# Reordered first loads, a first convolution by column quarters, and a moved average product in a one-core convolution chain

## The chip, the core and the metric

The kernel runs on one core of one Trainium2 chip. The metric is the device time of one execution in microseconds. A profile is one further execution, recorded by the hardware profiler; its engines are PE (TensorE matmul), PEld (its weight loads), DVE (VectorE), ACT (ScalarE), POOL (GpSimd) and SP (SyncE, which here only issues DMAs).

## The reference, cut to what matters

The input x is one image of 256 channels by 32 x 32 points, in fp32. Four layers follow one another, each with a residual:

```
# layer 0: masked grouped convolutions
o = relu(gconv1x1(x * m, w1)) * m        # 4 groups, 256 -> 64 channels
o = relu(gconv3x3(o, w2)) * m            # 64 -> 64
z = relu(gconv1x1(o, w3) + x)            # 64 -> 256
# layer 1: norm over the whole image, rank-8 projection
mu, var = mean(z), var(z)
y1 = Wd @ ((z - mu) * rsqrt(var + eps));  v = z + 0.3 * Wd.T @ y1
# layer 2: attention over the 1024 points, batch norm, residual
# layer 3: Taylor kernel attention, group norm, residual
```

The change touches layer 0, up to the second convolution, and the norm of layer 1. Layers 2 and 3 are left as they are.

## The kernel before

The image lies in SBUF as two tiles of 128 channels (k = 0, 1) by 1024 points; the host puts the even rows of the image in the first half of the columns (h = 0) and the odd rows in the second (h = 1). Every engine has its own list of instructions, in the order of the code, and the engines meet by semaphores alone; there is no planner. Each engine works through its list strictly in order, so an instruction that waits holds back all that stand behind it on that engine.

*Loads.* SP issues x in two loads of 128 rows of 4 KB (line 322), then pack_b, and the weights of layers 2 and 3. ACT issues pack_a (line 444): w1, the mask, w2 and w3, packed side by side, 1216 bytes a row.

*Constants.* When pack_a is there, DVE puts the two halves of w1 into a zeroed block layout (lines 643 and 644). ACT rounds w2 (line 450) and expands the mask (lines 451 and 454). DVE spreads the rounded w2 into blocks (lines 615 to 626, three instructions, the third of them line 622), takes the rest w2 - rounded w2 and spreads two blocks of that.

*First convolution, line 940.* PE opens with nine matmuls on zeros (line 931, `keep_warm`), waits for w1 and then forms, for k = 0 and 1 and both halves h, a product of 512 columns. The two halves go to two halves of the partitions of one PSUM bank, so an fp32 pair runs side by side. PE then puts a copy of x into the bank of the third convolution by an identity matrix (line 946).

*Mask and relu.* DVE multiplies by the mask (line 661) and applies relu and mask (line 664), for the first half of the rows and then the second. ACT and POOL write a copy shifted by a row (lines 461 and 379); the same is later done for the low part of the values.

*Second convolution, line 951.* Twelve products of 256 columns on the two halves of the rows, six on the shifted copy, and six on the low part. The third convolution (line 983) and the residual follow; ACT, DVE and POOL make z and its rounded part z_h from them, DVE collects the statistics of z (line 692) and POOL makes z_l = z - z_h for half of the tiles (line 396).

*The norm of layer 1.* DVE joins the statistics (line 707) and forms var + mean^2 per partition (line 710). On PE, behind 18 products of the projections of layer 2, stand the eight passes of y1 (line 1035), and behind them the product that averages over the partitions (line 1042). DVE forms the variance (lines 713 to 718) and then z_l of the third tile (line 719), POOL raises it to the power -1/2 (line 399), DVE forms the shift (lines 722 and 725), then z_l of the fourth tile and the joined weights ews (line 730). ACT applies scale and shift to y1 (line 498) and rounds it, DVE takes the low part, and PE closes the projections with line 1012.

Of the kernel before, what the change touches and what calls it, by code (L numbers as in the profile page):

```python
# [10 lines left out]
P = 128  # L11
# [27 lines left out]
A_W1, A_MASK, A_W2 = 0, KT * OC, KT * OC + MC * MC  # L39
# [6 lines left out]
WARM_START, WARM_CONV1, WARM_GRAM, WARM_BN, WARM_Z3 = 9, 1, 3, 5, 6  # L46


def build(nc, x, pack_a, pack_b, w2t, wz2t, w3t, wz3t, out):
# [6 lines left out]
    with ctx:  # L56
# [36 lines left out]
        w1bd = sb("w1bd", [P, KT * 96])  # L93
# [14 lines left out]
        z_mv = sb("z_mv", [P, 2])  # L108
        z_gl = sb("z_gl", [P, 2])
# [85 lines left out]
        def bank(b):  # L195
            return ps[:, b, :]
# [5 lines left out]
        CONV1, CONV2, CONV3 = 0, 1, 2  # L202
# [14 lines left out]
        w1c = pa[:, A_W1:A_W1 + KT * OC].rearrange("p (k o) -> p k o", k=KT)  # L217
# [8 lines left out]
        def ms(m):  # L226
            return slice(m * P, (m + 1) * P)

# [7 lines left out]
        def as32(ap):  # L236
# [3 lines left out]
        x_in = [sem(f"x_in{k}") for k in range(KT)]  # L240
# [4 lines left out]
        w1_zero, w1_ready, w2ch_ready, w2cl_ready, w2bdh_ready, w2bdl_ready, w3_ready = (  # L245
            sem(s) for s in ("w1_zero", "w1_ready", "w2ch_ready", "w2cl_ready", "w2bdh_ready", "w2bdl_ready", "w3_ready"))
# [196 lines left out]
        def _(act):  # L443
            act.dma_start(pa[:, :], pack_a).then_inc(pa_in, 16)
# [48 lines left out]
            nc.scalar.copy(ew_h[:, :], ew[:, :]).then_inc(ewh_ready, 1)  # L493
            nc.scalar.activation(ew_lo[:, :], ew[:, :], ACT.Identity, scale=sel_l[:, 0:1]).then_inc(ewlo_ready, 1)
# [117 lines left out]
        def _(dve):  # L612
# [17 lines left out]
            nc.vector.memset(w1bd[:, :], 0.0).then_inc(w1_zero, 1)  # L630
# [9 lines left out]
            w1v = w1bd[:, :].rearrange("p (k s) -> p k s", k=KT)  # L640
            dve.wait_ge(w1_zero, 1)
# [15 lines left out]
            dve.wait_ge(conv1_done, 2)  # L657
            dve.wait_ge(pad_zero, 4)
            inner = slice(1, SIDE + 1)
            for n, r in enumerate(CONV2_ROWS):  # L660
                nc.vector.tensor_tensor(c1m[:, r], bank(CONV1).rearrange("p (r c) -> p r c", c=SIDE)[:, r], m_rows[:, r],
                                        ALU.mult).then_inc(c1m_done, 1)
# [41 lines left out]
            for i in STATS_ORDER:  # L704
                stats(i)
            dve.wait_ge(zst_done, 2 * KT)
            nc.vector.bn_aggr(z_mv[:, :], z_st[:, :, :].rearrange("p i s -> p (i s)")).then_inc(zmv_done, 1)
            dve.wait_ge(zmv_done, 1)
# [4 lines left out]
            nc.vector.tensor_copy(z_gl[:, :], ps[:, ZAVG_BANK, 0:2]).then_inc(zgl_done, 1)  # L713
            dve.wait_ge(zgl_done, 1)
            nc.vector.scalar_tensor_tensor(out=z_nv[:, :], in0=z_gl[:, 0:1], scalar=z_gl[:, 0:1], in1=z_gl[:, 1:2],
# [3 lines left out]
            z_low(2)  # L719

# [4 lines left out]
            nc.vector.tensor_scalar(y1_b[:, :], wsum[:, :], z_nm[:, 0:1], None, ALU.mult).then_inc(y1b_done, 1)  # L725
            z_low(3)
# [199 lines left out]
        def _(pe):  # L926
# [9 lines left out]
            pe.wait_ge(w1_ready, 2)  # L936
            for k in range(KT):
                pe.wait_ge(x_in[k], 16)
                for h in range(2):
                    i = mm(ps[h * MID:(h + 1) * MID, CONV1, :], w1bd[:, k * MID:(k + 1) * MID], x_sb[:, k, hs(h)],  # L940
                           start=(k == 0), stop=(k == KT - 1))
                    if k == KT - 1:
                        i.then_inc(conv1_done, 1)
# [11 lines left out]
            pe.wait_ge(w2bdh_ready, 3)  # L955
# [74 lines left out]

            for i in range(2 * KT):
                pe.wait_ge(z_ready[i], 1)
# [5 lines left out]

            pe.wait_ge(const_ready, N_CONST)
            pe.wait_ge(e_ready, 1)  # L1040
            pe.wait_ge(zq_done, 1)
            mm(ps[:, ZAVG_BANK, 0:2], mean_w[:, :], z_mv[:, :], start=True, stop=True).then_inc(zavg_done, 1)
# [265 lines left out]
```

## Time and profile before

| | us |
|---|---|
| median of 3 runs | 93.32 (92.88 to 93.4) |
| profiled execution, its own time | 92.96 |
| its span, first to last instruction | 90.9 |
| PE busy in the span | 81.5 (90%) |
| DVE busy | 67.0 (74%) |
| ACT busy | 51.5 (57%) |
| POOL busy | 32.2 (35%) |

The span is shorter than the time of its execution by what lies before the first and behind the last instruction. A busy share is an average over all stages and says nothing on where the engine waited. The end of a matmul is modelled and includes its way through the array, so two neighbours overlap in the trace; the distance of their starts is what each occupies.

### The profile page before, as it was taken

The numbers are of one execution on the slowest core, as the hardware profiler recorded it, in microseconds if no ns is written. First come the engines' busy times: TensorE is split into PE (matmuls) and PEld (weight loads), VectorE is DVE, ScalarE is ACT, GpSimd is POOL, SyncE is SP. The second block draws the span as 40 slices with busy tenths as digits, with TensorE's granted clock in tenths as the row PEclk, the third lists the DMA queues.
The fourth block names the chain that finished last, engine by engine and source line by source line (L and its number), as shares of the span: only waits on it lengthen the run. The fifth ranks groups of instructions, "written<-read, shape, count | busy, mean of one in ns | idle before, by whom it ended". The sixth has DMA issues, their size and how long they took to land.

```text
span 90.9 us, 1337 instructions
## 1 busy us (share of the span) xinstructions
PE 81.5 (90%) x448; PEld 62.5 (69%) x450; DVE 67.0 (74%) x156; ACT 51.5 (57%) x96; POOL 32.2 (35%) x48
## 2 busy tenths in 40 slices
PE   3979999999986998999999999999998999999500
PEld 1323877683745886889898999999956888478300
DVE  5669965995587882999295759876699979695840
ACT  4153252991066839997794949810028537796630
POOL 6911373895304403911969552200040000001250
PEclk9999999999999999999999999999999999999997
DMA  1898000000000000000000000000000000000183
GB/s 20 337 398 310 0 0 0 0 0 0 0 4 0 7 0 0 0 0 0 7 4 0 0 0 0 0 0 7 0 0 0 0 0 0 0 0 0 48 288 130
DMA packets 2278, 3.54 MB, mean 39 GB/s; under 512 B 224, under 2 KB 1760, under 8 KB 2272
## 3 DMA queue, kind: packets, MB, share of 16 engines
q1 hardware_dynamic: 2128, 3.31, 10.1%
q10 hardware_dynamic: 144, 0.16, 0.6%
q8 instruction: 3, 0.05, 0.2%
q14 instruction: 3, 0.02, 0.1%
HBM read 2.42 MB, written 1.05 MB: 38 GB/s over the span
## 4 chain that ended last, share of the span: by engine, by line
PE 63%; DVE 10%; issue 6%; POOL 6%; ACT 5%; DMA 5%; ACTq 0%; DVEq 0%; POOLq 0%
PE ps L1126 13%; PE ps L1205 10%; PE ps L1108 8%; PE ps L1093 7%; PE ps L951 5%; DMA pa<-in_pack_a 5%; PE ps L1085 4%; POOL z_l L396 3%; PE ps L1251 2%; PE ps L940 2%; DVE bn_st L796 2%; PE ps L1012 2%; PE ps L931 2%; PE ps L1244 2%; DVE nmx L747 1%
## 5 line engine op out<-in xcount | busy, mean ns | idle before, releaser
L747 DVE TENSOR_REDUCE nmx<-ps 128x1 f32<-128x1024 f32 x8 | 9.8, 1222 | 5.6 <-PE ps L1093 5.6
L522 ACT CAST et_h<-ps 128x512 fp32r<-128x512 f32 x16 | 8.6, 589 | 3.5 <-PE ps L1108 2.9
L628 DVE TENSOR_TENSOR et_l<-ps,et_h 128x512 fp32r<-128x512 f32 x16 | 10.2, 681 | 0.4 <-ACT et_h L522 0.4
L516 ACT ACTIVATE ex<-ps,nmx 128x1024 f32<-128x1024 f32 x8 | 9.1, 1132 | 1.7 <-DVE nmx L747 1.7
L931 PE MATMUL ps<-warm 128*128 128x512 bf16 x22 | 7.1, 464 | 1.5 <-POOL warm L342 1.4
L1108 PE MATMUL ps<-ident,ex 128*128 128x128 f32 x64 | 8.4, 274 | 0.0
L1108 PEld LDWEIGHTS ps<-ident,ex 128*128 128x128 f32 x64 | 7.3, 140 | 1.0 <-issue 0.2
L422 POOL TENSOR_TENSOR v<-x_sb,z 128x512 f32<-128x512 f32 x4 | 5.2, 1303 | 5.1 <-ACT x_sb L528 5.0
L1085 PE MATMUL ps<-p_h,t_h 128*128 128x512 f32 x16 | 6.6, 414 | 0.3 <-ACT ex L516 0.3
L1093 PE MATMUL ps<-p_l,t_h 128*128 128x512 f32 x16 | 6.3, 395 | 0.0
L1093 PE MATMUL ps<-p_h,t_l 128*128 128x512 f32 x16 | 6.3, 393 | 0.0
L931 PEld LDWEIGHTS ps<-warm 128*128 128x128 bf16 x24 | 2.7, 118 | 4.5 <-issue 2.2
L414 POOL TENSOR_SCALAR ex<-ex,rinv 128x1024 f32<-128x1024 f32 x4 | 4.5, 1127 | 3.5 <-DVE rinv L767 3.5
L434 POOL TENSOR_TENSOR gn_rs<-gn_ve,mhalf 128x1 f32<-128x1 f32 x1 | 0.5, 547 | 14.5 <-DVE gn_ve L907 14.5
L1126 PE MATMUL ps<-et_l,g_h 128*128 128x256 f32 x32 | 5.1, 287 | 0.0
L993 PE MATMUL ps<-z_h,w_h 128*128 128x512 f32 x12 | 5.1, 422 | 0.0
L994 PE MATMUL ps<-z_h,w_l 128*128 128x512 f32 x12 | 4.7, 392 | 0.0
L1205 PE MATMUL ps<-z_h,w_h 128*128 128x256 f32 (+1 forms) x16 | 4.2, 346 | 0.4 <-ACT z_h L568 0.4
L1126 PE MATMUL ps<-et_h,g_h 128*128 128x256 f32 x32 | 4.6, 284 | 0.0
L428 POOL TENSOR_TENSOR bn_rs<-bn_ve,mhalf 128x1 f32<-128x1 f32 x2 | 1.1, 552 | 9.7 <-DVE bn_ve L809 9.7
L1126 PEld LDWEIGHTS ps<-et_l,g_h 128*128 128x128 f32 x32 | 4.4, 189 | 0.1
L1126 PE MATMUL ps<-et_h,g_l 128*128 128x256 f32 x32 | 4.5, 282 | 0.0
(202 smaller groups left out, 208.0 us busy)
## 6 DMA issues: line engine op xcount, KB each, us to landing
x_sb<-in_x SPq DMA_DIRECT2D x2, 512.0 KB, 4.6
out<-z SPq DMA_DIRECT2D x4, 128.0 KB, 2.0
out<-z SPq DMA_DIRECT2D x2, 256.0 KB, 2.5
w2t_sb<-in_w2t SPq DMA_DIRECT2D x1, 384.0 KB, 5.6
w3t_sb<-in_w3t SPq DMA_DIRECT2D x1, 384.0 KB, 5.9
pb<-in_pack_b SPq DMA_DIRECT2D x1, 164.0 KB, 5.0
pa<-in_pack_a ACTq DMA_DIRECT2D x1, 152.0 KB, 4.3
wz_sb<-in_wz2t SPq DMA_DIRECT2D x1, 128.0 KB, 5.5
```

Source lines behind the costliest of these rows:

```text
L422: nc.gpsimd.tensor_tensor(v[:, m, hs(h)], v0[:, m, hs(h)], z[:, m, hs(h)], ALU.add).then_inc(v_ready, 1)
L516: nc.scalar.activation(ex[:, i % 2, :], pair(SCORE[i]), ACT.Exp, bias=nmx[:, i:i + 1], accum_out=rsum[:, i:i + 1]).then_inc(ex_done, 1)
L522: nc.scalar.copy(et_h[:, b * HT:(b + 1) * HT, ms(i)], bank(TRANS + b).rearrange("p (j n) -> p j n", j=HT)).then_inc(eth_ready, 1)
L628: return nc.vector.tensor_tensor(dst, src, as32(high), ALU.subtract)
L747: nc.vector.tensor_reduce(nmx[:, i:i + 1], pair(SCORE[i]), axis=AX.X, op=ALU.max, negate=True).then_inc(mx_done, 1)
L931: mm(bank(b), warm[:, 0:P], warm[:, :], start=True, stop=True)
L993: mm(bank(b[h]), w2_h[:, k, cols], z_h[:, k, hs(h)], start=(k == 0), stop=False)
L1085: mm(b, t2_h[:, ms(i)], p2_h[:, hs(h)], start=True, stop=False)
L1093: j = mm(b, tpart[:, ms(i)], ppart[:, hs(h)], start=False, stop=(n == 1))
L1108: k = nc.tensor.transpose(ps[:, TRANS + b, ms(j)], ex[:, i % 2, ms(b * HT + j)], ident[:, :])
L1126: i = mm(ps[:, WSUM[q], qs(q % 2)], gpart[:, j, :], epart[:, j, qs(q)], start=(s == 0), stop=(s == W_PRODUCTS - 1), skip_group_check=True)
L1205: i = mm(ps[:, L3_BANKS[h][q], c.start - h * HALF:c.stop - h * HALF], w[:, k, (GCOL, PCOL, TCOL)[q]], xp[:, k, c], start=(n == 0 and k == ...
```

## The change

SP loads pack_a first, and then three quarters of x; ACT loads the first quarter. A quarter is one tile k and one half c of the columns of both halves h, so each row of it is two pieces of 1 KB. The first convolution runs per quarter pair c into two PSUM banks, its w1 arriving in block layout in pack_a (1600 bytes a row), and the zeroing and the two copies on DVE are gone. The identity product is cut into two, one of which stands between the two parts of the second convolution. The opening has six matmuls on zeros instead of nine, and the single one behind the identity product is gone. DVE's third block of w2 moves behind the first half of mask and relu. On ACT the shifted copy stands ahead of the rounding of the weights of layer 2. In the norm, ACT squares the mean (line 710 on DVE is gone), PE forms the average ahead of y1, in two products instead of one, DVE reads the second average straight from PSUM, and z_l of the third tile stands behind the shift.

```diff
-WARM_START, WARM_CONV1, WARM_GRAM, WARM_BN, WARM_Z3 = 9, 1, 3, 5, 6
+WARM_START, WARM_GRAM, WARM_BN, WARM_Z3 = 6, 3, 5, 6
...
-        CONV1, CONV2, CONV3 = 0, 1, 2
+        CONV1, CONV2, CONV3 = (0, 6), 1, 2
...
+        def quarter_of_halves(ap, c):
+            return ap.rearrange("p (h c n) -> p h c n", h=2, c=2)[:, :, c]
...
-            for k in range(KT):
-                sp.dma_start(x_sb[:, k, :], x[ms(k), :]).then_inc(x_in[k], 16)
+            sp.dma_start(pa[:, :], pack_a).then_inc(pa_in, 16)
+            for k, c in ((1, 0), (0, 1), (1, 1)):
+                sp.dma_start(quarter_of_halves(x_sb[:, k, :], c), quarter_of_halves(x[ms(k), :], c)).then_inc(x_in[KT * c + k], 16)
...
-            act.dma_start(pa[:, :], pack_a).then_inc(pa_in, 16)
+            act.dma_start(quarter_of_halves(x_sb[:, 0, :], 0), quarter_of_halves(x[ms(0), :], 0)).then_inc(x_in[0], 16)
...
+            act.wait_ge(pad_zero, 4)
+            shifted(c1_h, c1h_ready, 2, c1h2_ready)
             act.wait_ge(w2t_in, 16)
             nc.scalar.copy(w2_h[:, :, :], w2t_sb[:, :, :]).then_inc(w2h_ready, 1)
-            act.wait_ge(pad_zero, 4)
-            shifted(c1_h, c1h_ready, 2, c1h2_ready)
...
             nc.scalar.copy(ew_h[:, :], ew[:, :]).then_inc(ewh_ready, 1)
+            act.wait_ge(zmv_done, 1)
+            nc.scalar.activation(z_mv[:, 2:3], z_mv[:, 0:1], ACT.Square).then_inc(zq_done, 1)
...
-            nc.vector.memset(w1bd[:, :], 0.0).then_inc(w1_zero, 1)
...
-            nc.vector.tensor_copy(w1v[0:MID, :, 0:OC], w1c[0:MID]).then_inc(w1_ready, 1)
-            nc.vector.tensor_copy(w1v[MID:P, :, OC:2 * OC], w1c[MID:P]).then_inc(w1_ready, 1)
...
-            for i in expand(w2bd_h, w2c_h[:, :]):
-                i.then_inc(w2bdh_ready, 1)
+            high_blocks = expand(w2bd_h, w2c_h[:, :])
+            for _ in range(2):
+                next(high_blocks).then_inc(w2bdh_ready, 1)
...
-            dve.wait_ge(conv1_done, 2)
...
+                dve.wait_ge(conv1_done, 2 * (n + 1))
...
+                if n == 0:
+                    next(high_blocks).then_inc(w2bdh_ready, 1)
...
-            nc.vector.scalar_tensor_tensor(out=z_mv[:, 1:2], in0=z_mv[:, 0:1], scalar=z_mv[:, 0:1], in1=z_mv[:, 1:2],
-                                           op0=ALU.mult, op1=ALU.add).then_inc(zq_done, 1)
...
             nc.vector.tensor_scalar(z_ve[:, :], z_nv[:, :], -1.0, L1_EPS, ALU.mult, ALU.add).then_inc(zve_done, 1)
-            z_low(2)
-
             dve.wait_ge(zrs_done, 1)
...
             nc.vector.tensor_scalar(y1_b[:, :], wsum[:, :], z_nm[:, 0:1], None, ALU.mult).then_inc(y1b_done, 1)
+            z_low(2)
             z_low(3)
...
-            pe.wait_ge(w1_ready, 2)
...
+            pe.wait_ge(pa_in, 16)
+            def conv1(c):
+                for k in range(KT):
+                    pe.wait_ge(x_in[KT * c + k], 16)
+                    for h in range(2):
+                        i = mm(ps[h * MID:(h + 1) * MID, CONV1[c], 0:HALF // 2], w1bd[:, k * MID:(k + 1) * MID], x_sb[:, k, qs(2 * h + c)],
+                               start=(k == 0), stop=(k == KT - 1))
...
+            conv1(0)
             pe.wait_ge(id_ready, 1)
-            mm(bank(CONV3), ident[:, :], x_sb[:, 0, hs(0)], start=True, stop=False, skip_group_check=True)
-            keep_warm(WARM_CONV1, WARM_BANK[0])
+            residual(0)
+            conv1(1)
...
                 conv2(w2bd_l, 0, c1_h, r)
+                if n == 0:
+                    residual(1)
+            pe.wait_ge(w2bdh_ready, 3)
...
+            pe.wait_ge(const_ready, N_CONST)
+            pe.wait_ge(e_ready, 1)
+            pe.wait_ge(zq_done, 1)
+            mm(ps[:, ZAVG_BANK, 0:2], mean_w[:, :], z_mv[:, 0:2], start=True, stop=True)
+            mm(ps[:, ZAVG_BANK, 1:2], mean_w[:, :], z_mv[:, 2:3], start=False, stop=True, skip_group_check=True).then_inc(zavg_done, 1)
+
             for i in range(2 * KT):
                 pe.wait_ge(z_ready[i], 1)
...
-            mm(ps[:, ZAVG_BANK, 0:2], mean_w[:, :], z_mv[:, :], start=True, stop=True).then_inc(zavg_done, 1)
```

## Rows read from the trace of the kernel before

**Rows 1.** Chain that ended last, in order of time: start us, us, what.

```profile
0.79 4.34 DMA pa<-in_pack_a
...
5.67 1.94 PE ps L940 x8
...
8.88 4.76 PE ps L951 x24
...
19.11 2.55 POOL z_l L396 x2
```

**Rows 2.** Line 322, the two loads of x: issue ns and first and last start us, landing.

```profile
L322 SPq DMA_DIRECT2D x_sb<-in_x x2: 372/399/426, 0.8 to 1.2; - x2
...
DMA to landing us min/median/max: 4.1/4.6/5.0
```

**Rows 3.** Timeline of the norm: start us, us, what, [idle before <-releaser].

```profile
20.48 1.20 DVE L710 SCALAR_TENSOR_TENSOR z_mv<-z_mv 128x1 f32<-128x1 f32 x1
...
21.13 1.94 PE L1035 MATMUL ps<-z,wdt 128*64 128x512 f32 x8
...
23.00 0.38 PE L1042 MATMUL ps<-z_mv,mean_w 128*128 128x2 f32 x2
...
23.24 0.48 PE L993 MATMUL ps<-z_h,w_h 128*128 128x512 f32 x1
...
24.10 0.97 POOL L399 TENSOR_TENSOR z_rs<-z_ve,mhalf 128x1 f32<-128x1 f32 x1 [2.43 <-DVE z_ve L718]
...
24.71 1.29 PE L999 MATMUL ps<-z_l,w_h 128*128 128x512 f32 x5
...
25.48 0.68 DVE L628 TENSOR_TENSOR z_l<-z,z_h 128x512 fp32r<-128x512 f32 x1
...
26.08 0.88 DVE L730 SCALAR_TENSOR_TENSOR ews<-ew_h,sel_h,ew_lo 128x640 fp32r<-128x640 f32 x1
...
27.95 0.70 PE L1012 MATMUL ps<-y1s,ews 128*128 128x512 f32 x2 [0.77 <-DVE y1s L628]
```

**Rows 4.** Windows: stretch, length, five engines' busy, PEclk, DMA share, GB/s.

```profile
4.00:4.50 0.50, 0.50 (x3) 0.21 (x2) 0.00 (x0) 0.00 (x0) 0.50 (x1) 1.00 1.09 425
...
7.50:8.00 0.50, 0.50 (x3) 0.30 (x2) 0.49 (x2) 0.20 (x1) 0.00 (x0) 1.00 1.05 363
```

**Rows 5.** Timeline of the start, DVE.

```profile
5.64 0.63 DVE L618 TENSOR_TENSOR w2bd_h<-w2c_h,bm 128x192 fp32r<-128x192 f32 x2
...
6.19 0.55 DVE L622 TENSOR_TENSOR w2bd_h<-w2c_h,bm8s 128x384 fp32r<-128x384 f32 x1
...
6.65 0.30 DVE L628 TENSOR_TENSOR w2c_l<-pa,w2c_h 128x144 fp32r<-128x144 f32 x1
...
7.73 0.42 DVE L661 TENSOR_TENSOR ex<-ps,m_full 128x256 f32<-128x256 f32 x1
...
8.99 0.43 DVE L664 SCALAR_TENSOR_TENSOR et_h<-ex,m_full 128x256 fp32r<-128x256 f32 x1
```

**Rows 6.** Timeline of the start: PE's opening and identity, POOL's shifted copy.

```profile
1.37 3.68 PE L931 MATMUL ps<-warm 128*128 128x512 bf16 x9 [1.37 <-POOL warm L342]
...
7.53 1.13 PE L946 MATMUL ps<-x_sb,ident 128*128 128x512 f32 x2
...
9.61 0.76 POOL L379 TENSOR_SCALAR et_h<-et_h 64x510 fp32r<-64x510 f32 x1 [2.37 <-DVE et_h L664]
```

**Rows 7.** Line 428, a power of one column; line 447, ACT's opening.

```profile
L428 POOL TENSOR_TENSOR bn_rs<-bn_ve,mhalf x2: 552/552/552, 66.7 to 67.6; 128x1 f32<-128x1 f32 x2
...
L447 ACT ACT_TABLE_LOAD   x1: 1283/1283/1283, 1.2 to 1.2; - x1
L447 ACT ACTIVATE table_load<-warm x1: 203/203/203, 2.5 to 2.5; 128x1 f32<-128x1 bf16 x1
```

**Rows 8.** Timeline: five later matmuls on zeros.

```profile
78.11 1.24 PE L931 MATMUL ps<-warm 128*128 128x512 bf16 x5
```

**Rows 9.** DMA issues of the page: size, us to landing.

```profile
out<-z SPq DMA_DIRECT2D x2, 256.0 KB, 2.5
```

More of the change, by code:

```diff
@@ L107, in build @@
         z_st = sb("z_st", [P, 2 * KT, 6])
-        z_mv = sb("z_mv", [P, 2])
-        z_gl = sb("z_gl", [P, 2])
+        z_mv = sb("z_mv", [P, 3])
+        z_gl = sb("z_gl", [P, 1])
         z_nv = sb("z_nv", [P, 1])
@@ L214, in build @@
         WARM_BANK = (5, 1, 3)
-        w1c = pa[:, A_W1:A_W1 + KT * OC].rearrange("p (k o) -> p k o", k=KT)
+        w1bd = pa[:, A_W1:A_MASK]
         maskc = pa[:, A_MASK:A_MASK + MC * MC]
@@ L237, in as32 @@
             return ap.bitcast(f32)
-        x_in = [sem(f"x_in{k}") for k in range(KT)]
+        x_in = [sem(f"x_in{i}") for i in range(2 * KT)]
         pa_in, pb_in, w2t_in, wz2_in, w3t_in, wz3_in = (
@@ L244, in build @@
             sem(s) for s in ("warm_zero", "mask_step", "id_ready", "bm_ready", "bms_ready", "const_ready"))
-        w1_zero, w1_ready, w2ch_ready, w2cl_ready, w2bdh_ready, w2bdl_ready, w3_ready = (
-            sem(s) for s in ("w1_zero", "w1_ready", "w2ch_ready", "w2cl_ready", "w2bdh_ready", "w2bdl_ready", "w3_ready"))
+        w2ch_ready, w2cl_ready, w2bdh_ready, w2bdl_ready, w3_ready = (
+            sem(s) for s in ("w2ch_ready", "w2cl_ready", "w2bdh_ready", "w2bdl_ready", "w3_ready"))
         w2h_ready, w2l_ready, w3h_ready, w3l_ready = (sem(s) for s in ("w2h_ready", "w2l_ready", "w3h_ready", "w3l_ready"))
@@ L706, in _ @@
             dve.wait_ge(zst_done, 2 * KT)
-            nc.vector.bn_aggr(z_mv[:, :], z_st[:, :, :].rearrange("p i s -> p (i s)")).then_inc(zmv_done, 1)
-            dve.wait_ge(zmv_done, 1)
-            nc.vector.scalar_tensor_tensor(out=z_mv[:, 1:2], in0=z_mv[:, 0:1], scalar=z_mv[:, 0:1], in1=z_mv[:, 1:2],
-                                           op0=ALU.mult, op1=ALU.add).then_inc(zq_done, 1)
+            nc.vector.bn_aggr(z_mv[:, 0:2], z_st[:, :, :].rearrange("p i s -> p (i s)")).then_inc(zmv_done, 1)
             dve.wait_ge(zavg_done, 1)
-            nc.vector.tensor_copy(z_gl[:, :], ps[:, ZAVG_BANK, 0:2]).then_inc(zgl_done, 1)
+            nc.vector.tensor_copy(z_gl[:, :], ps[:, ZAVG_BANK, 0:1]).then_inc(zgl_done, 1)
             dve.wait_ge(zgl_done, 1)
-            nc.vector.scalar_tensor_tensor(out=z_nv[:, :], in0=z_gl[:, 0:1], scalar=z_gl[:, 0:1], in1=z_gl[:, 1:2],
+            nc.vector.scalar_tensor_tensor(out=z_nv[:, :], in0=z_gl[:, 0:1], scalar=z_gl[:, 0:1], in1=ps[:, ZAVG_BANK, 1:2],
                                            op0=ALU.mult, op1=ALU.subtract).then_inc(znv_done, 1)
@@ L934, in _, with residual @@
             keep_warm(WARM_START, WARM_BANK[0])
-            pe.wait_ge(w1_ready, 2)
[L937 to L943, printed above, removed]
+            pe.wait_ge(pa_in, 16)
[5 more added lines that the diff above has]
+                               start=(k == 0), stop=(k == KT - 1))
+                        if k == KT - 1:
+                            i.then_inc(conv1_done, 1)
+            def residual(c):
+                mm(ps[:, CONV3, qs(c)], ident[:, :], x_sb[:, 0, qs(c)], start=(c == 0), stop=False, skip_group_check=True)
+            conv1(0)
             pe.wait_ge(id_ready, 1)
-            mm(bank(CONV3), ident[:, :], x_sb[:, 0, hs(0)], start=True, stop=False, skip_group_check=True)
-            keep_warm(WARM_CONV1, WARM_BANK[0])
+            residual(0)
+            conv1(1)
             def conv2(w, b, c, rs=slice(0, ROWS), start=False, stop=False):
@@ L953, in conv2 @@
                 return i
-            pe.wait_ge(w2bdh_ready, 3)
+            pe.wait_ge(w2bdh_ready, 2)
             pe.wait_ge(w2bdl_ready, 2)
@@ L1273 @@
     w1 = arr(L0_conv_w1).reshape(G, OC, MID).transpose(0, 2, 1).reshape(KT, P, OC).transpose(1, 0, 2).reshape(P, KT * OC)
+    w1bd = np.zeros((2, MID, KT, MID), w1.dtype)
+    for k in range(KT):
+        for b in range(2):
+            o = OC * (2 * k + b)
+            w1bd[b, :, k, o:o + OC] = w1.reshape(2, MID, KT, OC)[b, :, k]
+    w1bd = w1bd.reshape(P, KT * MID)
     w2 = arr(L0_conv_w2).reshape(G, OC, OC, TAP, TAP).transpose(0, 2, 3, 4, 1).reshape(MID, TAP, TAP * OC)
@@ L1279 @@
     mask = np.repeat(arr(L0_conv_mask).reshape(G, MC * MC), OC, axis=0)
-    pack_a = np.concatenate([w1, twice(mask), w2, twice(w3)], axis=1)
+    pack_a = np.concatenate([w1bd, twice(mask), w2, twice(w3)], axis=1)
     wd = arr(L1_conv_W_down)
```

10 lines of the change are left out of this document (2 added, 8 removed).

## The prediction

> **What bounds the kernel now.** I read the shares of busy time first, and set them aside: PE is busy for 90% of the span, but that is a mean over stages, and this change works in the first 28 us alone. So I went to the chain of waits, and there to its first third. It begins with the landing of pack_a, 0.79 to 5.13 us; then the first convolution, 5.67 to 7.61, and the second, 8.88 to 13.64 [rows 1]. The reader is to see that the start is a chain of loads and of short DVE steps with PE waiting, not a lack of PE speed. The views of the loads show why: the second load of x is issued at 1.2 and lands 5.0 later, at 6.2 [rows 2], so even without pack_a's wait PE could not finish before 6.2 and two more products. Third comes the timeline of the norm: from 21.13, when the projections are through, to 27.95, when the closing products begin, PE idles between the pieces and at its end waits 0.77 for DVE [rows 3]. From there the chain is PE's own to the end of the attention, and nothing in it is tied to an absolute time; what is won before 27.95 arrives at the end.
>
> **Part A, loads to second convolution.** All times are from the span's start.
>
> *Loads.* The new kernel moves x and pack_a with 49 KB more (128 rows of 384 bytes) and x in pieces of 1 KB instead of 4 KB. In a stretch where x's long rows moved the rate was 425 GB/s, in one where rows of 1 to 1.5 KB moved it was 363 [rows 4]. x's 1.05 MB take 2.47 us at the one and 2.89 at the other: 0.42 more; 49 KB are 0.13. The last quarter then lands at 6.2 + 0.55 = 6.75. Bounds: not before 6.2, since more bytes go the same way in the same order; at the late end each load pays its time alone, priced with the rivals (10.8). I take 6.75, as the row at 363 is of loads in flight together, just as these are. pack_a and the first two quarters are 0.73 MB; pack_a and the first x tile, 0.68 MB, have landed at 5.13 [rows 1]. So the first pair is there at about 5.4 (0.13 for bytes, 0.15 for pieces). pack_a goes first on SP and shares the engines with ACT's quarter: in its own 205 KB and as much of the quarter, 0.35 MB less than those 0.68 have to move, so some 0.85 us before those two landed, 4.9 and 5.13: 4.05 to 4.3, and I take 4.15; at worst it lands with its pair, at 5.4.
>
> *DVE.* The blocks of w2 begin at 5.64, 0.51 behind pack_a, and the first mask product at 7.73; the third block, 6.19 to 6.65, is moved out [rows 5]. The two copies of w1 go, but ACT's rounding of w2 fills most of their 0.51; I take 0.4. So DVE is ready 0.4 + 2.09 - 0.46 = 2.03 behind pack_a, at 6.2. The first convolution's first quarter pair is done earlier: eight passes of 512 columns took 1.94 [rows 1], so a last pair of products with 256 columns is through 0.65 after its data, at 6.05. Mask, relu and the moved block take 0.42 + 0.43 + 0.46 and two short gaps, 1.4, to 7.6. The second quarter pair is there at 6.75 + 0.65 = 7.4 and hidden behind that by 0.2. Mask and relu of the second half end 0.88 later, at 8.5, where before they end at 9.42 [rows 5]: 0.9 won. With pack_a 0.3 earlier the loads would end it, at 8.3; with it at 5.4 it is 9.7, nothing won.
>
> *PE and the rest.* PE comes from the second quarter pair at 7.3. The first six passes of the second convolution take 0.8 (24 passes of 256 and 512 columns in 4.76 [rows 1], 0.13 for 256), to 8.1; half of the identity, 0.57 [rows 6], to 8.7, where nothing else waits; six more passes to 9.5. POOL's shifted copy, which ends 0.95 behind relu [rows 5, 6], is there at 9.45, so PE goes on at 9.5 where it was 10.4. From here on the order and the instructions are the old ones, 0.9 earlier. ACT's shifted copy no longer stands behind the rounding of layer 2's weights; in the trace POOL's copy is the last of the two, so I count it at nothing, as I do the rounding that moves back: POOL and PE use it after 12 us only. The removed zeroing on DVE lies before pack_a and is free. If the identity had no gap it would cost its 0.57.
>
> So A wins 0.9; bounds 0 (pack_a at 5.4) and 1.15 (pack_a at 3.85, the loads then ending it).
>
> **Part B, the norm.** On the old clock. ACT's square of one column takes 0.20 [rows 7], behind the joined statistics at 20.48, and is done at 20.75; the joining on DVE, which ended at 21.68 [rows 3], together with POOL's low parts at 21.66 [rows 1], leaves the path. PE is free for the average at 21.13. A product occupies PE for 0.24 (23.00 to 23.24), two 0.48, and the result is there at 21.13 + 0.24 + 0.38 = 21.75 instead of 23.38. DVE's three steps take 0.72 (23.38 to 24.10): 22.47. POOL's power took 0.97 beside DVE's low part of the third tile; that stands behind now, and two powers without company took 0.55 [rows 7]: 23.02. The shift is there 0.41 later (25.07 to 25.48): 23.45. y1's eight passes end at 21.13 + 0.48 + 1.94 = 23.55, so both meet. DVE then has both low parts, 0.68 each, and ews, 0.88: 25.7; from the end of ews to PE's closing products it was 0.99 (26.96 to 27.95), which makes 26.7. PE has 0.48, y1 in 1.87 (21.13 to 23.00), six projections in 1.47 (23.24 to 24.71) and eight low products of 0.23 (five in 1.29 with the way out of the array), together 5.66: 26.8. PE is the later by 0.1, and what was a wait for DVE is then PE's own work: 27.95 - 26.8 = 1.15 won. Queued behind the new wait of the average on PE are y1 and everything after, on ACT the low copy ews needs; neither is late while the square is done by 21.13. Bounds 0.75 (the power at its old 0.97 makes DVE last, at 27.15, and a little more) and 1.3 (the second product free).
>
> **Sum.** 0.9 + 1.15 = 2.05. The profiled execution took 92.96, 2.06 of it around its span; 92.96 - 2.05 = 90.9. The median of the three runs, 93.32, lies 0.36 above it; I put half of that, 0.18, on top: 91.1, and the same on each rival. The case's own range, by the bounds, is 90.7 to 92.4.
>
> **The clock, weighed.** Nine matmuls on zeros take 3.68 us, 0.41 each [rows 6], where five of the same form later take 0.25 each [rows 8]: the opening runs at the lower of the two levels, 1.2 GHz, though the windows print a granted clock of 1.00 there [rows 4]. The first convolution (1.94 for eight passes) runs like the same form of y1 at 21.13 (1.94 too), at 2.4 GHz [rows 1, 3]. Now there are six: they end at about 1.37 + 6 x 0.41 = 3.85, and PE then idles until the first quarter, about 1 us, where it idled 0.6. The Trainium skill, "TensorE: Matmul & The Clock Gate", section "Why this matters for your kernels", asks for a sustained run of matmuls ahead of what counts and for no idle gaps between bursts, which speaks against this edit; the slow opening here agrees with it, and by it the first two rivals come about.
>
> **Rivals.**
> (1) *The clock comes late, mildly.* It rises only at about 8, in the first convolution. From 4.95 each quarter product pair takes double: the four pieces and the half identity, 0.86 each, end at 8.8 instead of 7.4, relu at 9.75 instead of 8.5. A becomes -0.3, the sum -0.85: 92.3. For it: fewer and shorter openings. Against: six of the nine are left, and real products follow 1 us behind.
> (2) *The clock comes late, and it is slower.* Same place; at 1.2 GHz until 11.5. The second convolution's first six passes take 1.5, the half identity 0.86, so the second half starts at 11.6 and all ends 1.9 later than before: 92.96 + 0.18 + 1.9 - 1.15 = 93.9. It decides from about 10: if the clock is up by then the norm still pays for it. For and against as in (1).
> (3) *The loads pay one after another.* A lone store of 256 KB takes 2.5 us from issue to landing [rows 9]. If pack_a and SP's three quarters each took that in turn, the last would land at 0.8 + 4 x 2.5 = 10.8, relu would end at 12.4, A be -3.0 and the time 95.0. Against: the second x tile lands 1.3 us behind the first [rows 2], with no such time between. The Trainium skill, "DMA: Bandwidth & Descriptors", section "Bandwidth", asks for loads of a MiB or more, as small ones waste the rate; the trace agrees only as far as 363 against 425.
> (4) *The quarters save nothing.* pack_a does not overtake x and lands with its pair at 5.4: A is 0, the sum -1.15: 92.0. For it: pack_a landed behind the x tile issued beside it, 5.13 against 4.9.
> (5) *The square is late.* If it needs a table, 1.28 [rows 7], it is done at 22.05 and PE with all behind it waits 0.9 more: B is 0.25, the time 92.0. Against: line 447 is the one table load of the whole trace [rows 7], though line 585 squares on ACT too.
>
> **How the numbers follow.** Forecast 0.58, (1) 0.12, (2) 0.05, (3) 0.03, (4) 0.14, (5) 0.08. A measurement of this kernel can't tell less than about 0.5% from no change, 0.47 us, so faster is below 92.85. Forecast, (4) and (5) and most of (1) lie there: 0.83; the rest of (1) and the edges of the others are within: 0.09; (2) and (3) slower: 0.08. The range 90.2 to 92.4 takes in (1), (4), (5) and, below, both parts at their better bounds (90.7) with 0.5 to spare for an early last quarter; it leaves out (2), (3) and some edge of (1).
>
> **What would show it.** Landing of pack_a at about 4.15 and of the last quarter at 6.75; the end of relu's second half near 8.5; the second convolution's end 0.9 before 13.64; 0.65 for a last pair of 256 columns (1.1 or more: the clock). In the norm, the average's end at 0.6 behind the last projection, the power in 0.55, and PE starting the closing products some 5.7 after the average without a wait. A start of y1 well behind the projections would be rival (5). The prediction is wrong if the closing products start less than 1 us earlier than 27.95.

## The result, and the profile after

| | before | after |
|---|---|---|
| median, 20 executions each | 93.25 us (92.82 to 93.83) | 93.17 us (91.79 to 94.86) |
| profiled execution: its time, span | 92.96, 90.9 | 92.45, 90.7 |

The forecast of 91.1, and its range of 90.2 to 92.4, lie below the median. The ratio is 0.9891 (95%: 0.9861 to 0.992); this and all later ratios leave out executions more than 1.5% above the fastest of their kernel, so it says 1.0 us where the medians say 0.1. What is new is the spread: before lies within 1 us, after within 3. Nine of the 20 executions are below 92.5 (median 92.08), eleven above 93.

The profiled execution is one of the nine. Its chain of waits (start us, us, what) opens so:

```profile
1.25 4.86 DMA x_sb<-in_x
6.15 0.65 PE ps L939 x4
...
8.16 0.65 PE ps L939 x4
8.81 0.95 PE ps L954 x6
10.19 3.88 PE ps L954 x18
```

A load of x heads it, where before pack_a did [rows 1]; the second convolution ends at 14.07 instead of 13.64. The loads' own line (issue ns and starts, landing) gives the last landing: issued at 2.6, 5.5 later, 8.1.

```profile
L325 SPq DMA_DIRECT2D x_sb<-in_x x3: 594/611/621, 1.2 to 2.6; - x3
...
DMA to landing us min/median/max: 4.9/5.5/5.6
```

The windows show it as a rate: the last column falls to 186 and 115 GB/s, where before had 425 in the first of the two stretches [rows 4]. The DMA share, the column ahead of it, falls too.

```profile
4.00:4.50 0.50, 0.45 (x3) 0.32 (x4) 0.50 (x3) 0.47 (x2) 0.50 (x3) 1.00 0.76 186
4.50:5.00 0.50, 0.50 (x4) 0.00 (x0) 0.47 (x3) 0.16 (x1) 0.43 (x1) 1.00 0.64 115
```

So PE waits 1.11 inside the first quarter pair, and DVE waits for PE twice; the two timelines of the start (start us, us, what, idle before and releaser), PE's and then DVE's:

```profile
1.37 2.74 PE L929 MATMUL ps<-warm 128*128 128x512 bf16 x6 [1.37 <-POOL warm L345]
4.16 0.88 PE L939 MATMUL ps<-x_sb,pa 128*64 128x256 f32 x4
6.15 0.65 PE L939 MATMUL ps<-x_sb,pa 128*64 128x256 f32 x4 [1.11 <-DMA x_sb<-in_x]
```

```profile
6.97 0.42 DVE L662 TENSOR_TENSOR ex<-ps,m_full 128x256 f32<-128x256 f32 x1 [1.67 <-PE ps L939]
...
8.88 0.42 DVE L662 TENSOR_TENSOR ex<-ps,m_full 128x256 f32<-128x256 f32 x1 [0.56 <-PE ps L939]
9.34 0.42 DVE L665 SCALAR_TENSOR_TENSOR et_h<-ex,m_full 128x256 fp32r<-128x256 f32 x1
```

Relu's second half ends at 9.76, not at 8.5 and not at the old 9.42 [rows 5]. The norm, in contrast, goes as drawn (the rows that answer to [rows 3]):

```profile
20.92 0.20 ACT L498 ACTIVATE z_mv<-z_mv 128x1 f32<-128x1 f32 x1 [0.51 <-DVE z_mv L710]
...
21.48 0.28 PE L1040 MATMUL ps<-z_mv,mean_w 128*128 128x2 f32 x2
...
21.62 0.36 PE L1041 MATMUL ps<-z_mv,mean_w 128*128 128x1 f32 x2
...
21.91 1.94 PE L1047 MATMUL ps<-z,wdt 128*64 128x512 f32 x8
...
22.69 0.57 POOL L402 TENSOR_TENSOR z_rs<-z_ve,mhalf 128x1 f32<-128x1 f32 x1 [0.58 <-DVE z_ve L717]
...
27.09 0.62 PE L1018 MATMUL ps<-y1s,ews 128*128 128x512 f32 x2
```

PE comes to the closing products without a wait, 5.61 behind the end of the projections (21.48, where the average starts); before it was 6.82 (21.13 to 27.95). They start 0.86 earlier than before: 1.21 won in the norm, 0.35 lost ahead of it. The last piece of z at the end of the chain, before and then after:

```profile
87.11 0.48 DVE z L919
```

```profile
86.13 0.48 DVE z L917
```

It starts 0.98 earlier, so nothing is given back on the way. Only behind it the stores end: at 90.7, 4.57 later, where before it was 3.79 (90.9). A second profiled execution of the same kernel has 4.09 there, so the change does not cost that much there every time.

### The profile page after: what moved, and what is told of

Its sections match the earlier page's. It is cut to its first block, busy times and chain, and to the rows that moved or that the text cites. A ratio compares the mean times of both kernels' runs of the same rounds, so it can differ in the third digit from the quotient of the medians.

```text
span 90.7 us, 1354 instructions
## 1 busy us (share of the span) xinstructions
PE 81.0 (89%) x458; PEld 63.3 (70%) x458; DVE 65.1 (72%) x152; ACT 51.7 (57%) x97; POOL 31.9 (35%) x48
## 4 chain that ended last, share of the span: by engine, by line
PE 76%; DVE 7%; DMA 5%; ACT 3%; issue 1%; POOL 1%; SPq 0%; ACTq 0%; DVEq 0%
PE ps L1133 13%; PE ps L1212 10%; PE ps L1115 8%; PE ps L1100 7%; DMA x_sb<-in_x 5%; PE ps L954 5%; PE ps L1092 4%; PE ps L999 3%; PE ps L1005 3%; PE ps L1000 3%; PE ps L1258 2%; PE ps L989 2%; PE ps L939 2%; PE ps L1047 2%; DVE bn_st L794 2%; PE ps L978 2%
## 5 line engine op out<-in xcount | busy, mean ns | idle before, releaser
L929 PE MATMUL ps<-warm 128*128 128x512 bf16 x20 | 6.2, 454 | 1.4 <-POOL warm L345 1.4
L929 PEld LDWEIGHTS ps<-warm 128*128 128x128 bf16 x20 | 2.1, 114 | 3.4 <-POOL warm L345 1.4
```

Source lines behind the costliest of these rows:

```text
L929: mm(bank(b), warm[:, 0:P], warm[:, :], start=True, stop=True)
```

## The experiments

In the first runs two theories stood against each other: with six opening matmuls the moment at which the clock rises varies from execution to execution, and the quarters land in time (C), or the late quarter loads alone spread the time (L). Neither came true as it stood; from the runs with other numbers of opening matmuls on, C has both losses, the clock and the late landing. The rivals of each run stand in its expectation.

**The changed kernel again** (no edit).

> The changed kernel once more, for a second profile of its start. Theory L (the quarter loads of x are what scatters: 1 KB pieces, 4 KB apart): the time scatters from 91.8 to 94.9 as in the 20 runs, and the profile shows single pieces that take 0.3 to 1.5 us and a last quarter that lands anywhere from 6.0 to 8.5 us. Theory C (the clock): the quarters land by 6.5 us and the first products of 256 columns start 0.43 us apart instead of 0.21 for longer than the opening. Theory R (the chip is simply disturbed in some runs, whatever the loads): then the kernel before scatters as much beside it.

Median 93.32 (91.53 to 94.84, 12 executions), ratio 0.988 [0.9826, 0.9935]. The profiled execution was the longest one. PE's timeline:

```profile
6.62 1.12 PE L939 MATMUL ps<-x_sb,pa 128*64 128x256 f32 x4 [1.40 <-DMA x_sb<-in_x]
...
8.83 1.98 PE L939 MATMUL ps<-x_sb,pa 128*64 128x256 f32 x8
...
13.48 0.54 PE L954 MATMUL ps<-et_h,w2bd_l 128*128 128x256 f32 x3
...
29.99 0.62 PE L1018 MATMUL ps<-y1s,ews 128*128 128x512 f32 x2
```

Eight products of 256 columns take 1.98, close to twice the 1.08 of 2.4 GHz that a fence further down shows; PE is at 1.2 GHz up to some 13 us, with the second convolution half through. The closing products start at 29.99, 2.90 later than in the other execution of the very same kernel. The last load landed at 8.0 here as well, so the loads don't make the difference between the two; but 8.0 is late, where C had 6.5.

**The kernel before with six opening matmuls**

```diff
-WARM_START, WARM_CONV1, WARM_GRAM, WARM_BN, WARM_Z3 = 9, 1, 3, 5, 6
+WARM_START, WARM_CONV1, WARM_GRAM, WARM_BN, WARM_Z3 = 6, 1, 3, 5, 6
```

> The kernel before with six matmuls on zeros at the opening in place of nine, and nothing else. Theory C: scatter of 2 to 3 us and a median 0.7 to 1 us above the kernel before, with the fastest runs at its level. Theory L: no difference from the kernel before (92.8, scatter 1 us).

Median 94.64: 92.62 once, and 94.45 to 94.8 five times. One number alone takes the old kernel from 93.15 to 94.64. Its first convolution, 1.94 long before [rows 1]:

```profile
1.37 2.74 PE L931 MATMUL ps<-warm 128*128 128x512 bf16 x6 [1.37 <-POOL warm L342]
5.54 3.68 PE L940 MATMUL ps<-x_sb,w1bd 128*64 128x512 f32 x8 [1.43 <-DVE w1bd L644]
...
29.73 0.70 PE L1012 MATMUL ps<-y1s,ews 128*128 128x512 f32 x2 [0.77 <-DVE y1s L628]
```

PE idled 1.43 behind the opening, and then all eight passes ran at the lower level. The closing products are 1.78 late, close to the 1.74 by which the first convolution is longer.

**The changed kernel with nine opening matmuls**

```diff
-WARM_START, WARM_GRAM, WARM_BN, WARM_Z3 = 6, 3, 5, 6
+WARM_START, WARM_GRAM, WARM_BN, WARM_Z3 = 9, 3, 5, 6
```

> The changed kernel with nine matmuls on zeros at the opening, as before, in place of six. Theory C (two losses: with six the clock rises at a moment that differs from run to run, 4.2 to 13.2 us in the profiles so far, and apart from that the quarters land late): the clock rises within 8 us in every run, the scatter falls from 3 to about 1 us, and what stays is the late landing: relu's second half ends at 9.75 where before it ends at 9.42, so 92.8 - 1.45 (the norm alone) + 0.35 = 91.7. Theory L (the loads alone scatter the time): 93.3 with 3 us of scatter, as with six.

Median 92.18 (91.81 to 92.66, 6 executions), ratio 0.9891 [0.9852, 0.9931]. The spread is gone (0.85 instead of 3.3), and so are the executions above 93. That is C from the other side. The loads are as late as with six (last at 8.5). Relu's second half ends at 10.39, where 9.75 was expected, and the time is 0.5 above the 91.7 expected.

**The norm part alone**: before, with the norm's edits of the change and nothing else, run three times.

```diff
+            nc.scalar.activation(z_mv[:, 2:3], z_mv[:, 0:1], ACT.Square).then_inc(zq_done, 1)
...
-            z_low(2)
-
...
+            z_low(2)
...
+            mm(ps[:, ZAVG_BANK, 0:2], mean_w[:, :], z_mv[:, 0:2], start=True, stop=True)
+            mm(ps[:, ZAVG_BANK, 1:2], mean_w[:, :], z_mv[:, 2:3], start=False, stop=True, skip_group_check=True).then_inc(zavg_done, 1)
...
-            mm(ps[:, ZAVG_BANK, 0:2], mean_w[:, :], z_mv[:, :], start=True, stop=True).then_inc(zavg_done, 1)
```

> The kernel before with the part on the norm alone (square on ACT, average ahead of y1, the third low part behind the shift); loads and first convolution as before. By the working of the prediction 1.15 us less: 92.1 where the kernel before has 93.25, with the scatter of the kernel before, and the closing products 5.7 us behind the average without a wait. If the gain of the norm were eaten later, 93.

> The kernel before with the norm part of the change alone, again, on the same chip as the proposed better kernel. Expected 1.3 to 1.6 us below before (ratio 0.983 to 0.986), closing products at 26.9.

> The norm part of the change alone, beside the eight loads on the same chip: 1.3 to 1.6 us below before (ratio 0.983 to 0.986), as twice already.

Medians 91.32, 91.57 and 91.51; ratios 0.9837 [0.9795, 0.9879], 0.983 [0.9793, 0.9867] and 0.9821 [0.9777, 0.9865]: 1.47, 1.49 and 1.70 below before. The closing products of the first:

```profile
22.55 0.57 POOL L399 TENSOR_TENSOR z_rs<-z_ve,mhalf 128x1 f32<-128x1 f32 x1 [0.64 <-DVE z_ve L716]
...
26.95 0.62 PE L1009 MATMUL ps<-y1s,ews 128*128 128x512 f32 x2
```

Against before, that is 1.0 earlier; it is 0.98 in the second (26.97) and 1.45 in the third (26.50). Counted from the start of the second convolution, which is later or earlier with the clock, the three agree: 17.91 to 17.93, where before has 19.18, so 1.25 to 1.27 is won. The norm part alone is better than the whole change; what the change does to loads, opening and first convolution therefore costs time. With nine opening matmuls that cost is the distance between the ratios, 0.9891 against 0.9837: some 0.5.

**Why the quarters are late.** First, the addresses: x laid out in DRAM in four contiguous 256-KB blocks, one a quarter.

```diff
-                sp.dma_start(quarter_of_halves(x_sb[:, k, :], c), quarter_of_halves(x[ms(k), :], c)).then_inc(x_in[KT * c + k], 16)
+                sp.dma_start(quarter_of_halves(x_sb[:, k, :], c), x_quarter(k, c)).then_inc(x_in[KT * c + k], 16)
...
```

> The changed kernel with x laid out by the host in four blocks of 256 KB, one for each quarter, so that the pieces of 1 KB lie one behind the other in memory; number and size of the pieces stay. Theory L in its form 'the address pattern': the stalls go, the last quarter lands by 6.3 us, the time is 91.2 with a scatter of 0.6. Theory L in its form 'the size and number of pieces': nothing changes, 93.2 and a scatter of 3 us. Theory C: no change.

Median 93.62 (90.85 to 94.7, 6 executions), ratio 0.9848 [0.9762, 0.9934]. The quarters of SP land 5.2 to 5.3 behind an issue at 1.2 to 2.6, the last at 7.8 (8.0 to 8.5 in the three profiled executions without the blocks): the addresses in DRAM are not what makes them late.

Then whole tiles of 4-KB rows, pack_a first, first tile on ACT, six opening matmuls as in the change:

```diff
-            for k, c in ((1, 0), (0, 1), (1, 1)):
-                sp.dma_start(quarter_of_halves(x_sb[:, k, :], c), quarter_of_halves(x[ms(k), :], c)).then_inc(x_in[KT * c + k], 16)
+            sp.dma_start(x_sb[:, 1, :], x[ms(1), :]).then_inc(x_in[1], 16)
...
```

> The changed kernel with x loaded in two whole tiles of 4 KB rows, the first by ACT, the second by SP behind pack_a; everything else stays. Theory L in either form: the scatter falls to that of the kernel before (1 us), the second tile lands at about 6.4 us, relu's second half ends near 8.6 us, the time is 91.3. Theory C: the scatter stays, as six matmuls on zeros stay, and the median is near 93.

Median 92.65 (91.48 to 93.32, 12 executions), ratio 0.9902 [0.9852, 0.9951]. The last tile lands at 6.4, with 418 to 434 GB/s from 4 to 5.5 us. With six opening matmuls the time spreads here too, by 1.8, less than the 3 of C and more than the 1 of L.

Tile halves, 128 rows of one 2-KB piece a load, nine opening matmuls:

```diff
...
+                sp.dma_start(x_sb[:, k, hs(h)], x[ms(k), hs(h)]).then_inc(x_in[KT * h + k], 16)
...
```

> after_warm9 with x again in four loads of 256 KB, but each of a half of the columns of a tile, so 128 pieces of 2 KB instead of 256 of 1 KB; products wait for what they read. If the size or number of the pieces makes the loads late: the last load lands by 6.7 us (8.1 with pieces of 1 KB) and the time is 91.3. If the number of loads makes them late: it lands at 7.8 or later and the time is 91.9 or more.

Median 92.52 (92.2 to 94.18), ratio 0.9921 [0.9887, 0.9954]. The last load lands at 6.7, but the first pair of quarters now needs all four halves, relu's second half ends at 10.11, and the 91.3 expected are missed. I took this for the size of the pieces. The next two runs were to confirm it: each quarter in two loads of 128 single 1-KB pieces, and all four quarters on SP's queue with pack_a on ACT's.

```diff
-                sp.dma_start(quarter_of_halves(x_sb[:, k, :], c), quarter_of_halves(x[ms(k), :], c)).then_inc(x_in[KT * c + k], 16)
+                for h in range(2):
+                    sp.dma_start(x_sb[:, k, qs(2 * h + c)], x[ms(k), qs(2 * h + c)]).then_inc(x_in[KT * c + k], 16)
...
```

> The changed kernel with nine opening matmuls, x in eight loads of 128 pieces of 1 KB each (two per quarter) instead of four loads of 256 pieces; order and queues kept. Theory P (the size of the piece makes the quarters late): the last piece of x lands at 7.8 us or later, as with four loads (8.55), and the last first-convolution product starts behind it. Rival Q (what makes them late is 256 pieces or two-part rows in one load): the last lands at 6.8 or earlier, as the 128 pieces of 2 KB did (6.71).

> The changed kernel with nine opening matmuls, all four quarters of x on SP's queue in the order of use, pack_a alone on ACT's, as before the change. Theory P (small pieces): the last quarter still lands at 7.8 or later. Rival R (two queues at work on x at once hold each other up): it lands at 6.8 or earlier. In both pack_a lands later than 3.37, as it no longer goes ahead of SP's quarters: 4 to 5.

The eight loads, one execution of 90.96, refuted it. Same bytes, same 1-KB pieces, same order, and the last piece lands at 7.1: not the 6.8 of rival Q, but far from the 8.5 of four loads. In three later executions of the same loads it is 6.6, 7.0 and 7.6. Windows of the four loads, of the eight, and of the halves, each with nine opening matmuls:

```profile
4.50:5.00 0.50, 0.50 (x3) 0.00 (x0) 0.47 (x3) 0.16 (x1) 0.43 (x1) 1.00 0.63 162
```

```profile
4.50:5.00 0.50, 0.50 (x3) 0.00 (x0) 0.26 (x1) 0.47 (x3) 0.43 (x1) 1.00 1.10 381
```

```profile
4.50:5.00 0.50, 0.50 (x3) 0.00 (x0) 0.08 (x1) 0.49 (x2) 0.42 (x1) 1.00 1.08 414
```

The pieces of 1 KB move at 381 GB/s here when each load has one per row, and at 162 when it has two. One queue changes nothing: four quarters on SP land the last at 8.4, the time is 92.47, and pack_a, expected at 4 to 5, lands at 3.3 all the same. So an early pack_a does not need to be first on SP. It goes with the slow quarters beside it: 3.3 to 3.4 with them, 3.8 to 4.3 with the eight loads, 4.8 to 5.1 with whole tiles.

Left were two readings: too many pieces in a load, or rows in two parts. Eight loads of 64 rows, first of two 1-KB pieces a row, then of one 2-KB piece:

```diff
...
+                for r in range(2):
+                    sp.dma_start(quarter_of_halves(x_sb[r * 64:(r + 1) * 64, k, :], c), quarter_of_halves(x[k * P + r * 64:k * P + (r + 1) * 64, :], c)).then_inc(x_in[KT * c + k], 16)
...
```

> The changed kernel with nine opening matmuls, x in eight loads of 64 rows of two 1-KB pieces (128 pieces a load, as in the eight loads of 128 single pieces that landed by 7.1, but each row in two parts as in the change). Theory Q1 (256 pieces in one load are what is late): last landing at 7.2 or earlier, time 90.7 to 91.3. Rival Q2 (rows in two parts are what is late): last landing at 7.8 or later, time 91.9 to 92.5 as with four loads.

> Tile halves in eight loads of 64 rows of one 2-KB piece, nine opening matmuls (four loads of 128 rows landed by 6.71). Theory Q2 (rows in two parts are late, not loads of 64 rows): last landing at 7.2 or earlier. Rival Q3 (the eight loads of 64 two-part rows, last at 8.21, were late for their 64 rows): last landing at 7.8 or later.

The first landed its last piece at 8.2 (median 92.55, ratio 0.9926 [0.9882, 0.997]), which would speak for the two parts; but the second, with one piece a row, was late as well, at 7.9 (93.36 in its one execution). Eight loads over 64 rows are late with single pieces too, so the first decides nothing, and the two readings stay open. One row of the profile goes with lateness in all of them: the time that SP needs to issue a load. Eight loads of 128 single 1-KB pieces (the execution with 7.6), then eight of 64 single 2-KB pieces:

```profile
L326 SPq DMA_DIRECT2D x_sb<-in_x x6: 419/432/432, 1.2 to 3.6; - x6
...
DMA to landing us min/median/max: 3.2/3.5/4.0
```

```profile
L326 SPq DMA_DIRECT2D x_sb<-in_x x6: 527/596/597, 1.2 to 4.3; - x6
...
DMA to landing us min/median/max: 3.5/3.9/4.5
```

Whole tiles take 0.42 to issue, halves 0.43, single 1-KB pieces 0.43, all in time; the change's quarters 0.61, the blocks 0.61, the 64-row loads 0.60, all late. For the 64-row loads it is most of the lateness by these rows: the last is issued at 4.3 (4.5 with two-part rows) instead of 3.6 and lands 3.6 (3.8) behind that, inside the 3.2 to 4.0 of the loads over 128 rows. For the change's quarters it is not: their last is issued at 2.6, the last half at 2.2, but it lands 5.5 behind its issue against 4.5. What holds them up in flight stays open.

**Is the first part worth anything with its loads in time?** The eight loads with nine opening matmuls, timed on two chips, the second beside the norm part alone, and the same with six:

> The eight loads of 128 pieces of 1 KB with nine opening matmuls again, timed. The whole change with loads in time: part A wins what the forecast said, relu's second half near 8.9, closing products at 26.2 to 26.3, time 90.7 to 91.2 (ratio 0.974 to 0.980). Rival: the one execution of 90.96 was an early one, and it is 91.5 to 92.2 like the four loads.

> The eight loads of single 1-KB pieces with nine opening matmuls, on the same chip as the norm part alone. Theory (loads in time add the 0.6 by which the closing products start earlier in the two profiled executions, 26.34 against 26.95): 0.4 to 0.7 us below the norm part alone. Rival (what the loads win in the profiled execution they lose in the others, or at the end): 0.2 below to 0.2 above it.

> The same eight loads with the change's six opening matmuls. Theory C (six opening matmuls leave the clock's rise to chance): executions scatter over 2 us or more, from 90.7 up to 94, median 91.5 to 93. Rival: the scatter came of the late loads; with loads in time PE idles less behind the opening, the clock rises by 6.5 and the time is 90.6 to 91.2 within 1 us.

With nine: 91.64 (ratio 0.9852 [0.9815, 0.9889]) and 91.31 (0.9793 [0.9752, 0.9834]); beside it the norm part alone had 91.51. So the repaired part is worth about 0.2 on one chip, the rival's edge and not clear of the noise, as the two intervals overlap; the first expectation of 90.7 to 91.2 missed. The closing products of the two kernels side by side, eight loads and then norm part, start together:

```profile
26.53 0.62 PE L1020 MATMUL ps<-y1s,ews 128*128 128x512 f32 x2
```

```profile
26.50 0.62 PE L1009 MATMUL ps<-y1s,ews 128*128 128x512 f32 x2
```

In other profiled executions they start at 26.23 and 26.34 with the eight loads and at 26.95 and 26.97 with the norm part, so one pair alone decides little. Of the 0.6 that I had seen between two of these, some 0.45 was the clock, which rises at a slightly different moment even with nine (the norm part's first convolution took 2.42 there and 1.94 here).

With six: 93.04 (92.05 to 93.55), ratio 1.0003 [0.9973, 1.0033]. Loads in time, and still 1.4 slower than with nine on the same chip, with ratios that don't overlap. PE idled only 0.72 behind the opening here:

```profile
4.83 1.98 PE L941 MATMUL ps<-x_sb,pa 128*64 128x256 f32 x8 [0.72 <-DMA x_sb<-in_x]
...
7.88 1.98 PE L941 MATMUL ps<-x_sb,pa 128*64 128x256 f32 x8
```

The first lot with nine, from the kernel beside the norm part:

```profile
5.25 1.08 PE L941 MATMUL ps<-x_sb,pa 128*64 128x256 f32 x8
```

With six, both lots of eight products run at the lower level. So the loss of the opening does not need the late loads. The spread is smaller with loads in time, though: 1.5, where the expectation had 2 or more.

Nor are nine a guarantee. Two of the eight executions with tile halves (94.16 and 94.18) and two of the seven with two-part rows over 64 rows (93.88 and 93.96) lie over 1 us above the others of their kernel. These four have no profile, so their cause is not shown. But even in the profiled, shorter execution of the latter, PE idled 0.57 behind nine matmuls and the first four products then took 1.11, as at the lower level, where four take 0.65 at the higher:

```profile
5.96 1.11 PE L941 MATMUL ps<-x_sb,pa 128*64 128x256 f32 x4 [0.57 <-DMA x_sb<-in_x]
```

**A version below both.** The norm part, w1 in blocks, nine opening matmuls, pack_a first on SP, whole tiles, the first convolution tile by tile, both halves of the identity behind it; once with DVE's third high block of w2 behind relu's second half, once with all three ahead as before the change. Of the two edits against the changed kernel, what concerns the block, the first and then the second:

```diff
...
-                if n == 0:
+                if n == 1:
                     next(high_blocks).then_inc(w2bdh_ready, 1)
...
```

```diff
...
-            high_blocks = expand(w2bd_h, w2c_h[:, :])
-            for _ in range(2):
-                next(high_blocks).then_inc(w2bdh_ready, 1)
+            for i in expand(w2bd_h, w2c_h[:, :]):
+                i.then_inc(w2bdh_ready, 1)
...
-                if n == 0:
-                    next(high_blocks).then_inc(w2bdh_ready, 1)
...
```

> A proposed better kernel: the changed one with nine matmuls on zeros, x in two whole tiles, the first convolution tile by tile (both quarter pairs of the first tile, then of the second), the identity product undivided in time behind it, and the third block of w2 behind relu's second half. By Theory C and by landings as in x_whole (pack_a 4.96, tiles 5.15 and 6.39) relu's second half ends at 8.9, 0.5 before the kernel before, and with 1.45 of the norm the time is 90.9 with a scatter of 1 us. If the clock isn't the cause of the scatter: 92 or more with 2 us of it.

> A proposed better kernel: the norm part and w1 in blocks from the change, nine opening matmuls, x in two whole tiles with pack_a first on SP, first convolution tile by tile, all three high blocks of w2 ahead of mask and relu. Theory: relu's second half ends at 9.2 to 9.4 and, without the block of DVE behind it, the third low block starts by 9.9 (10.74 beside the late high block), so the closing products start at 26.7 (27.04) and the time is 91.0 to 91.3, 0.2 to 0.4 below the norm part alone. Rival: the start wins nothing more, since POOL's shifted copy sets the end of the second convolution either way: 91.5 to 91.7.

The first: 91.62, ratio 0.9831 [0.9796, 0.9867], where 90.9 was expected, and no better than the norm part alone. The moved block pushes the third low block back, which then stretches to 0.98:

```profile
9.29 0.55 DVE L626 TENSOR_TENSOR w2bd_h<-w2c_h,bm8s 128x384 fp32r<-128x384 f32 x1
9.76 0.98 DVE L626 TENSOR_TENSOR w2bd_l<-w2c_l,bm8s 128x384 fp32r<-128x384 f32 x1
10.66 0.68 DVE L669 SCALAR_TENSOR_TENSOR ex<-ex,m_full 128x512 f32<-128x512 f32 x1
```

The second: 91.05 (90.84 to 91.59), ratio 0.9779 [0.9734, 0.9824], inside the expected 91.0 to 91.3, 2.0 below before and 0.5 below the norm part on the same chip. Four of its six executions (up to 91.14) lie below all six of the norm part (from 91.33), two among them; the two intervals overlap. Relu's second half ends at 9.32 (9.37 in the first), the third low block starts at 9.23 and takes 0.55, and PE comes to the closing products at 26.63 (27.04):

```profile
5.41 2.29 PE L935 MATMUL ps<-x_sb,pa 128*64 128x256 f32 x16 [0.39 <-DMA x_sb<-in_x]
...
26.63 0.62 PE L1013 MATMUL ps<-y1s,ews 128*128 128x512 f32 x2
```

## Why the prediction was wrong, step by step

By its own test the prediction is wrong: the closing products should start at least 1 us earlier than before, and they start 0.86 earlier in one profiled execution and 2.04 later in the other. In the sum 0.9 + 1.15 it is the 0.9 of part A that failed, for two reasons: the late clock stood in the sum at nothing, and the last quarter came 1.35 later than its term.

**The clock: the step that failed most.** The forecast saw that six matmuls end at 3.85 and leave a gap, and gave a late clock 0.17 in rivals (1) and (2). Against it stood "six of the nine are left, and real products follow 1 us behind". The runs show that this argument does not hold: with six, 11 of the 20 executions are above 93, and up to 94.86, where rival (2) gave 93.9; one edit does it to the kernel before (93.15 to 94.64) and undoes it in the changed one (92.18). The 0.41 is a mean over the nine [rows 6]. One by one, two matmuls of before's opening took 1.06, and only the last two were quicker:

```profile
3.05 1.06 PE L931 MATMUL ps<-warm 128*128 128x512 bf16 x2
```

```profile
4.33 0.72 PE L931 MATMUL ps<-warm 128*128 128x512 bf16 x2
```

So the clock rose there behind 4.33, in matmuls that the change takes out; nothing in the trace of before showed that six would do. The Trainium skill, "TensorE: Matmul & The Clock Gate", section "Why this matters for your kernels", asks for a sustained run of matmuls first, and the runs agree: 1.0 to 1.5 us between the medians with six and with nine, in three kernels. What the gap behind the opening does is not separated from what the length of the opening does, but the gap alone doesn't decide: with six, PE idled 1.17 in the profiled execution with whole tiles and found the higher level, and 0.72 in that with eight loads and found the lower.

**The last quarter: 6.75 forecast, 8.1 measured (8.5 with nine matmuls).** The term was sized by 363 GB/s, the rate of rows of 1 to 1.5 KB in flight before [rows 4]. That is right for 1-KB pieces one to a row (381, last landing 7.1), and wrong for the form in which the change loads them (115 to 186 in that execution). The late bound, 10.8, was that of rival (3). "No such time between" loads in the trace of before was no evidence on loads of another form.

**pack_a: 4.15 forecast, 3.4 measured.** The sign was right, but the gain goes with the slow quarters. The working also has a slip: 0.68 MB less twice 0.205 are 0.27 and not 0.35, which would put it at 4.3 to 4.5, further off.

**What follows the loads: right terms, another path.** The last pair took 0.65 behind its data and mask and relu 0.88, as forecast. But the forecast had DVE's own work end last, with the second quarter pair hidden behind it by 0.2; in the trace DVE waits 0.56 for that pair. That the stretch from the last landing to the end of relu's second half comes out alike, 1.75 forecast (6.75 to 8.5) and 1.65 in the trace (8.1 to 9.76), is partly luck. PE's six first passes, half the identity and POOL's copy come in the order drawn. With an input 1.35 later, A is -0.34 where +0.9 was forecast. In effect rival (4) came true, the quarters save nothing, but not by its mechanism: pack_a was early, the quarters late.

**The norm: 1.15 forecast, 1.21 to 1.27 in the traces, 1.47 to 1.70 in time.** Average 0.50 behind the projections (forecast 0.62), power 0.57 (0.55), closing products 5.61 behind them and without a wait (5.66). The square took 0.20 with no table load, so rival (5) is out. Why the three timed comparisons give 0.2 to 0.5 more than the timelines isn't settled.

**Nothing is given back** between the closing products and the last z, as forecast. The stores' end 0.78 later in the one execution shortened its gain to 0.2 in span; it did not come back in that size.

So of the forecast 2.05 the norm brought its share and more, the late loads turned the 0.9 of part A into a loss of 0.3 to 0.5, and the opening took from nothing to 3, execution by execution. Part A repaired is worth about 0.2 by quarters, not clear of the noise, and about 0.5 by whole tiles; 0.9 was not reached.

## What to carry to other kernels

Matmuls on zeros at the start are judged by the first products behind them, by the distance from one start to the next, in several executions: cutting three of nine saved nothing here and cost up to 3 us in some. A rate read from one form of load doesn't size another form; here the issue time of the load and the rate in windows of 0.5 us showed the difference in the first profile. When a change has two halves, time each alone: here one half was worth more than the whole.

## What the runs showed of the hardware

- In the two windows from 4 to 5 us, four loads of 128 rows in two 1-KB parts moved 115 to 254 GB/s (three profiled executions), eight loads of 128 single 1-KB pieces 340 to 383 (four), and whole 4-KB rows 410 to 428 (before, and the change with whole tiles). Loads over 64 rows of single 2-KB pieces were slow too (279 and 246). The Trainium skill, "DMA: Bandwidth & Descriptors", section "Specifications", puts 512 bytes as the smallest transfer for line rate; here 1-KB pieces kept the rate or lost it by the form of the load, and the measurement decides.
- SP needed 0.42 to 0.43 us to issue a load of the forms that came in time and 0.60 to 0.61 for the late ones (medians).
- With six opening matmuls PE worked at 1.2 GHz until shortly behind 4 us in one execution and until 13 us in another of the same kernel; in the latter the windows print a granted clock of 1.00 at 4, 8 and 11 us, so the distance between the starts of equal products is the view that tells.
